# Moving weight splits and a root on VectorE, and one rounding step to ScalarE, in a fused RNN, mixture-of-experts and modulated-projection kernel

## Chip, cores and metric

One core of one Trainium2 chip runs the whole kernel. The metric is the device time of one launch in microseconds (us): the median over several runs. All inputs and outputs are float32 and lie in HBM.

## The reference, cut to what matters

The input x has 32 sequences of 32 tokens with 128 features, so 1024 tokens; cond is 32 rows of 128. Four layers follow each other, each added to its input:

```python
x = x + rnn0(x, cond)      # h_t = tanh(x_t Wx0 + h_{t-1} Wh0 + b0), 32 steps
x = x + rnn1(x, cond)      # the same with its own weights, on the new x
x = x + moe(x, cond)       # below
x = x + proj(x, cond)      # (x * ys) W3 * rsqrt((ys*ys) (W3*W3) + 1e-8), ys = cond / sqrt(128)

def moe(x, cond):
    w = top2(softmax(gate(mean over tokens of x) * (1 + scale) + shift))   # scale, shift from cond
    out = gelu(x SW1 + sb1) SW2 + sb2                                      # the shared expert
    for e in range(4):                                                     # experts, 128 -> 512 -> 128
        out += w[:, e] * mask[e] * (gelu(x EW1[e] + eb1[e]) EW2[e] + eb2[e])
```

Expert 1 leaves the middle third of the tokens out, expert 2 the first third.

## The kernel before, in words

Activations lie transposed: features on the 128 partitions, tokens as columns, in the order of time step and then sequence. The five engines run five instruction lists of their own, written out by hand and tied by semaphores. Each engine works strictly through its own list, so an instruction that waits holds up all that stands behind it in its list.

TensorE (PE), ScalarE (ACT) and VectorE (DVE) each loop over the same counter s, called a step, from 0 to 112 (ALL_STEPS = 113). What an engine does in step s, and in which order, is set in its loop: lines 761 to 803 for PE, 336 to 349 for ACT, 567 to 615 for DVE.

- Steps 0 to 31 run layer one, one time step each: PE multiplies, ACT takes the tanh (L307), PE needs it for the next step. Steps 6 to 37 run layer two in the same way (PE L671 and L677, ACT L311), six steps behind (LAG).
- From step 11 on the experts run beside it. The work is cut into 12 units (UNITS, line 25): an expert and a range of time steps. Each unit has four blocks of 128 hidden features, so there are 48 blocks k. Block k's first product ("up", 128 to 512, L700 to L702) stands on PE in step 11 + 2k, its second ("down", L725 to L727) in step 18 + 2k, which is seven steps later. Units 0 and 1 (blocks 0 to 7) use plain float32 products. From block 8 on each operand is split into a rounded part and a remainder (hi and lo), and three products stand for one.
- Between up and down, block k passes ACT and DVE, both in step 11 + 2k of their lists. ACT takes the gelu (L321). Then the result is rounded to hid_hi, and DVE subtracts to get hid_lo (L465), which releases down. Who rounds depends on the constant PSUM_FROM = 15: below it ACT writes the gelu to SBUF and DVE rounds (L461); from it on ACT leaves the gelu in PSUM and rounds it itself (L326), after a wait for its own gelu.
- With the gelu left in PSUM, the bank is free for up(k+4) only when DVE has made hid_lo (lines 690 to 694).
- DVE also splits the expert weights, once per expert: split_up (L380, L382) and split_down (L387, L389), each a rounding copy and a subtraction of 128x512. They stand in the steps that SPLIT_STEP gives (line 47). Within a step they come before that step's hidden split, and before gate_ranks, gate_exp and the unit ends.
- The experts' first steps are: expert 3 up in step 35 and down in 42, expert 1 in 51 and 58, expert 0 (late units) in 59 and 66, expert 2 in 75 and 82.
- DVE sums layer two's results for the gate (x2_quad, every fourth step, the last in step 37; gate_sums in step 38). PE makes the gate's logits in step 43 (L795) and must wait for gate_sums. DVE's gate arithmetic follows in steps 44, 47, 50 and 53, and PE spreads the weights in step 62 (L799). From then on GpSimd (POOL) weights and adds the units' results (L272 to L291); before, it has nothing to do there. A unit's end on DVE (L494) stands in step 18 + 2k of the unit's last block.
- The projection's root (demod) is made by DVE in steps 7 to 10: sum plus epsilon, a guess by integer arithmetic (L418, L419) and three Newton steps of three chained instructions (L423 to L425). It is read first by last_layer (L559), whose PE part stands in step 101. PE's small product for the gate's scale and shift, in step 14, writes the PSUM bank that the sum is read from, and waits for the guess.

Of the kernel before, what the change touches and what calls it, by code (L numbers as in the profile page):

```python
# [5 lines left out]
B, T, D, H, E = 32, 32, 128, 512, 4  # L6
# [6 lines left out]
EPS = 1e-8  # L13
SHARED = E
# [23 lines left out]
GATE_END = GATE_SPREAD + 1  # L38
# [5 lines left out]

X_CHUNKS = [(0, 1, 0, None), (1, 2, 1, 1), (2, 4, 2, 3), (4, 8, 0, 5)]
SPLIT_ORDER = [SHARED, 3, 1, 0, 2]
SPLIT_STEP = {SHARED: (12, 14), 3: (18, 20), 1: (24, 26), 0: (28, 30), 2: (32, 34)}


WARM_START, WARM_WAIT = 7, 2  # L50
WARM_STEP = [2] * 2 + [1] * 14
SMALL_END = FILL0 + 2 * AHEAD + 1
PSUM_FROM = 15
PLAIN_UNITS = 2
PLAIN = PLAIN_UNITS * NB


NEWTON = 3


def build(nc, x, cond, wx0, wh0, b0, wx1, wh1, b1, gate_w, gate_b, time_w, time_b,
          ew1, eb1, ew2, eb2, sw1, sb1, sw2, sb2, w3, out):
    f32, f32r, i32, bf16 = mybir.dt.float32, mybir.dt.float32r, mybir.dt.int32, mybir.dt.bfloat16
    ALU, ACT, AX = mybir.AluOpType, mybir.ActivationFunctionType, mybir.AxisListType
    ctx = ExitStack()
    with ctx:
# [3 lines left out]
        def sem(name):  # L70
            return ctx.enter_context(nc.semaphore(name))
# [39 lines left out]
        s_eps = sb("s_eps", [P, D])  # L111
# [23 lines left out]
        y_ps = [bank(f"y_ps{i}") for i in range(2)]  # L135
# [15 lines left out]
        x_ps, xT_ready = sem("x_ps"), sem("xT_ready")  # L151
        list_ps, bias_col_ready = sem("list_ps"), sem("bias_col_ready")
        sig_tanh, silu_ready, mod_ps = sem("sig_tanh"), sem("silu_ready"), sem("mod_ps")
        demod_in, demod_ps, demod_ready = sem("demod_in"), sem("demod_ps"), sem("demod_ready")
        prep, mod_ready = sem("prep"), sem("mod_ready")
        pre1_ready, pre2_ready, tanh1_done, tanh2_done = (sem(n) for n in ("pre1_ready", "pre2_ready", "tanh1_done", "tanh2_done"))
        x1_ready, x2_sum, x2_top, x2_ready = sem("x1_ready"), sem("x2_sum"), sem("x2_top"), sem("x2_ready")
# [25 lines left out]
        def gelu_out(k, n):  # L183
            return hid[:, k % HB, 0:n] if k < PSUM_FROM else hid_ps[k % HPS][:, 0:n]

# [12 lines left out]
        def x1_at(s):  # L198
            return s // G if s < T and s % G == G - 1 else None
# [98 lines left out]
        def _(act):  # L298
# [14 lines left out]
            def gelu(k):  # L313
                e, j, _, n = block(k)
                act.wait_ge(hid_mm, k + 1)
                if HB <= k < PSUM_FROM:
                    if k - HB < PLAIN:
                        act.wait_ge(down_done, k - HB + 1)
                    else:
                        act.wait_ge(hid_ready, k - HB - PLAIN + 1)  # L320
                nc.scalar.activation(gelu_out(k, n), hid_ps[k % HPS][:, 0:n], ACT.Gelu_apprx_tanh,  # L321
                                     bias=bias_col[:, e * NB + j:e * NB + j + 1]).then_inc(hid_act, 1)
                if k >= PSUM_FROM:
                    act.wait_ge(hid_act, k + 1)
# [30 lines left out]
        def _(dve):  # L355
# [17 lines left out]
            def chained(ins):  # L373
                preps[0] += 1
                ins.then_inc(prep, 1)
                dve.wait_ge(prep, preps[0])
# [31 lines left out]
            def mod_out():  # L408
                dve.wait_ge(mod_ps, 1)
                chained(nc.vector.tensor_tensor(mod[:], y_ps[1][0:B, 0:2 * E], timeb_sb[:], ALU.add))  # L410
                nc.vector.tensor_scalar(mod[:, 0:E], mod[:, 0:E], 1.0, None, ALU.add).then_inc(mod_ready, 1)

            def demod_guess():

                dve.wait_ge(demod_ps, 1)
                chained(nc.vector.tensor_scalar(s_eps[:], y_ps[1][:, 0:D], EPS, None, ALU.add))
                half = newton[:, 0, :].bitcast(i32)
                chained(nc.vector.tensor_scalar(half, s_eps[:].bitcast(i32), 1, None, ALU.logical_shift_right))  # L418
                nc.vector.tensor_scalar(demod[:].bitcast(i32), half, -1.0, float(0x5F3759DF), ALU.mult, ALU.add).then_inc(demod_ready, 1)  # L419

            def demod_newton(i):
                dve.wait_ge(demod_ready, i + 1)
                chained(nc.vector.tensor_tensor(newton[:, 0, :], demod[:], demod[:], ALU.mult))  # L423
                chained(nc.vector.scalar_tensor_tensor(newton[:, 1, :], newton[:, 0, :], -0.5, s_eps[:], ALU.mult, ALU.mult))
                nc.vector.scalar_tensor_tensor(demod[:], newton[:, 1, :], 1.5, demod[:], ALU.add, ALU.mult).then_inc(demod_ready, 1)  # L425
# [27 lines left out]
            def hidden_split(k):  # L453
# [4 lines left out]
                if k >= HB:  # L458
                    dve.wait_ge(down_done, k - HB + 1)
                if k < PSUM_FROM:  # L460
                    nc.vector.tensor_copy(hid_hi[:, k % HB, 0:n], gelu_out(k, n)).then_inc(hid_top, 1)  # L461
# [105 lines left out]
            for s in range(ALL_STEPS):  # L567
                if s < STEPS:
                    if x1_at(s) is not None:
                        x1_piece(x1_at(s))  # L570
                    if x2_at(s) is not None:
                        x2_quad(x2_at(s))
                for c, (_, _, _, at) in enumerate(X_CHUNKS):
                    if s == at:
                        tokens_out(c)
                if s == 6:
                    dve.wait_ge(list_ps, 1)
                    nc.vector.tensor_copy(bias_col[:], hid_ps[3][:, 64:64 + NROWS]).then_inc(bias_col_ready, 1)
                if s == 3:
                    demod_inputs()  # L580
                if s == 7:
                    demod_guess()
                if s in range(8, 8 + NEWTON):
                    demod_newton(s - 8)
                if s == 11:
                    gate_inputs()
                if s == 15:
                    mod_out()
                for e in SPLIT_ORDER:
                    if SPLIT_STEP[e][0] == s:  # L590
                        split_up(e)
                    if SPLIT_STEP[e][1] == s:
                        split_down(e)
                if slot(s)[0] is not None:
                    hidden_split(slot(s)[0])
                if unit_end(s) in shared_units:
                    shared_unit(unit_end(s))
                if unit_end(s) in late_units:
                    late_unit(unit_end(s))
                if s == GATE_STEP - 1:  # L600
                    gate_sums()
                if s == GATE_LOGITS + 1:
                    gate_logits()
                if s == GATE_LOGITS + 4:
                    gate_ranks()
                if s == GATE_LOGITS + 7:
                    gate_exp()
                if s == GATE_LOGITS + 10:
                    gate_weights()
                if s == GATE_SPREAD:  # L610
                    dve.wait_ge(wbc_ps, 1)
                    nc.vector.tensor_copy(w_bc[:].rearrange("p e b -> p (e b)"), rnn_ps[1][:, 0:E * B]).then_inc(w_ready, 1)  # L612
                for g, (_, _, _, before) in enumerate(GROUPS):
                    if s == (ALL_STEPS - before if g < len(GROUPS) - 1 else ALL_STEPS - 1):
                        last_layer(g)

        @blk.tensor
        def _(pe):
# [142 lines left out]
            for s in range(ALL_STEPS):  # L761
                if s < T:
                    recurrent_one(s)
                if LAG <= s < STEPS:
                    recurrent_two(s - LAG)
                for c, (_, _, _, at) in enumerate(X_CHUNKS):
                    if s == at:
                        tokens_in(c)
                if s < len(WARM_STEP):
                    if s == SMALL_END:  # L770
                        pe.wait_ge(mod_ready, 1)
                    keep_warm(WARM_STEP[s], y_ps[0] if s < SMALL_END else y_ps[1])
                if s == 6:

                    pe.wait_ge(list_in, 64)
                    nc.tensor.transpose(hid_ps[3][:, 64:64 + NROWS], bias_list[:], ident[0:NROWS, 0:NROWS]).then_inc(list_ps, 1)
                if s == 14:
                    pe.wait_ge(demod_ready, 1)
                    pe.wait_ge(silu_ready, 3)
                    nc.tensor.matmul(y_ps[1][0:B, 0:2 * E], sig[:, 2, :], timew_sb[:], start=True, stop=True).then_inc(mod_ps, 1)  # L780
                if s == 6:
                    pe.wait_ge(demod_in, 2)
                    nc.tensor.matmul(y_ps[1][:, 0:D], ys_sq[:].rearrange("p t b -> p (t b)"), w3_sq[:],
                                     start=True, stop=True).then_inc(demod_ps, 1)
                if s == FILL0:
                    pe.wait_ge(bias_col_ready, 1)
                up_block, down_block = slot(s)
                if up_block is not None:
                    up(up_block)
                if down_block is not None:  # L790
                    down(down_block)
                if s == GATE_LOGITS:
                    pe.wait_ge(agg_ready, 3)
                    for c in range(3):
                        last = nc.tensor.matmul(rnn_ps[0][0:B, 0:E], agg[:, c, :], gatew_sb[:, c, :], start=c == 0, stop=c == 2)  # L795
                    last.then_inc(logit_ps, 1)
                if s == GATE_SPREAD:
                    pe.wait_ge(diag_ready, 1)
                    nc.tensor.matmul(rnn_ps[1][:, 0:E * B], ones[:], w_diag[:].rearrange("p e b -> p (e b)"),  # L799
                                     start=True, stop=True).then_inc(wbc_ps, 1)  # L800
                for g, (_, _, _, before) in enumerate(GROUPS):
                    if s == ALL_STEPS - before:
                        last_layer(g)
# [25 lines left out]
```

## Time and profile before

| what | us |
|---|---|
| median of 3 runs (lowest to highest) | 95.11 (94.83 to 95.38) |
| the profiled execution's own time | 95.6 |
| its span in the trace | 93.8 |
| PE busy, DVE busy, ACT busy, POOL busy | 86.6, 64.1, 60.3, 18.7 |

The span runs from the first to the last instruction that the profiler saw; about 1.8 us of the execution's time lie around it. A busy PE is not a PE at its peak, since matmuls overlap and their ends are modelled; the start times of its instructions, one after the other, are what to read. Times in rows are in us from the start of the span.

### The profile page before, as it was taken

How to read it: one execution, taken by the hardware profiler on the slowest of the kernel's cores; microseconds unless marked ns; L12 is line 12 of the kernel's file. 1: busy time of each engine (PE TensorE's matmuls, PEld its weight loads, DVE VectorE, ACT ScalarE, POOL GpSimd, SP SyncE). 2: the span in 40 equal slices, each digit the busy share in tenths (PEclk: the TensorE clock that was granted, in tenths of full speed). 3: DMA queues.
4: the chain of work that ended last, by engine and by line, in shares of the span. 5: the costliest groups of instructions: out<-in, count | busy, mean ns of one | idle time of the engine just before them, and what ended most of it. 6: DMA issues, size and time to landing. Idle time of an engine off the chain costs nothing.

```text
span 93.8 us, 1627 instructions
## 1 busy us (share of the span) xinstructions
PE 86.6 (92%) x515; PEld 71.9 (77%) x515; DVE 64.1 (68%) x177; ACT 60.3 (64%) x150; POOL 18.7 (20%) x33
## 2 busy tenths in 40 slices
PE   5999999999999999999899999999999999999710
PEld 1365777888999996878688888888888899999700
DVE  0012648996967999999996799673864848778330
ACT  0413346767776777655768998898989989944000
POOL 4880000000000000000000000099250505663200
PEclk9999999999999999999999999999999999999995
DMA  0586999200000000000000000000000000000221
GB/s 11 166 199 148 257 335 328 64 0 0 3 0 3 0 7 0 0 0 0 0 0 0 0 0 7 0 0 0 3 0 0 0 0 0 7 3 23 81 72 48
DMA packets 6246, 4.14 MB, mean 44 GB/s; under 512 B 515, under 2 KB 5566, under 8 KB 6238
## 3 DMA queue, kind: packets, MB, share of 16 engines
q1 hardware_dynamic: 5862, 3.82, 14.4%
q0 software_dynamic: 192, 0.14, 0.6%
q10 hardware_dynamic: 184, 0.08, 0.3%
q8 instruction: 4, 0.07, 0.2%
q14 instruction: 4, 0.03, 0.1%
HBM read 3.52 MB, written 0.52 MB: 43 GB/s over the span
## 4 chain that ended last, share of the span: by engine, by line
PE 85%; DVE 4%; ACT 3%; issue 1%; POOLq 1%; POOL 1%; DVEq 0%
PE y_ps L621 8%; PE hid_ps L700 8%; PE rnn_ps L660 8%; PE hid_ps L702 8%; PE hid_ps L701 7%; PE y_ps L725 7%; PE y_ps L727 7%; PE y_ps L726 7%; PE rnn_ps L677 7%; PE hid_ps L698 3%; PE y_ps L721 3%; PE rnn_ps L654 3%; PE rnn_ps L671 3%; PE rnn_ps L739 2%; ACT hid L321 1%
## 5 line engine op out<-in xcount | busy, mean ns | idle before, releaser
L465 DVE TENSOR_TENSOR hid_lo<-hid_ps,hid_hi 128x512 fp32r<-128x512 f32 (+4 forms) x33 | 18.7, 575 | 10.1 <-ACT hid_hi L326 9.8
L321 ACT ACTIVATE hid_ps<-hid_ps,bias_col 128x512 f32<-128x512 f32 (+4 forms) x33 | 18.8, 570 | 4.6 <-PE hid_ps L702 3.2
L326 ACT ACTIVATE hid_hi<-hid_ps 128x512 fp32r<-128x512 f32 (+4 forms) x33 | 16.7, 508 | 1.0
L307 ACT ACTIVATE h<-rnn_ps,cond_col 128x32 f32<-128x32 f32 x32 | 9.1, 285 | 11.0 <-PE rnn_ps L660 10.9
L700 PE MATMUL hid_ps<-x_hi,up_hi 128*128 128x512 f32 (+4 forms) x40 | 14.5, 363 | 0.0
L725 PE MATMUL y_ps<-hid_hi,dn_hi 128*128 128x512 f32 (+4 forms) x40 | 14.5, 363 | 0.0
L701 PE MATMUL hid_ps<-x_lo,up_hi 128*128 128x512 f32 (+4 forms) x40 | 14.1, 352 | 0.0
L702 PE MATMUL hid_ps<-x_hi,up_lo 128*128 128x512 f32 (+4 forms) x40 | 14.1, 352 | 0.0
L726 PE MATMUL y_ps<-hid_hi,dn_lo 128*128 128x512 f32 (+4 forms) x40 | 14.0, 351 | 0.0
L727 PE MATMUL y_ps<-hid_lo,dn_hi 128*128 128x512 f32 (+4 forms) x40 | 14.0, 350 | 0.0
L660 PEld LDWEIGHTS rnn_ps<-h,wh_sb 128*128 128x128 f32 x64 | 10.2, 194 | 3.5 <-ACT h L307 2.7
L677 PE MATMUL rnn_ps<-h,wh_sb 128*128 128x32 f32 x64 | 11.7, 265 | 0.4 <-ACT h L311 0.4
L660 PE MATMUL rnn_ps<-h,wh_sb 128*128 128x32 f32 x64 | 11.3, 259 | 0.5 <-ACT h L307 0.5
L621 PE MATMUL y_ps<-warm_src 128*128 128x512 bf16 x27 | 10.7, 462 | 1.1 <-DVE warm_src L356 1.1
L272 POOL TENSOR_TENSOR w_ys<-w_bc,ysT 128x32 f32<-128x32 f32 x1 | 0.3, 256 | 54.1 <-DVE w_bc L612 54.1
L677 PEld LDWEIGHTS rnn_ps<-h,wh_sb 128*128 128x128 f32 x64 | 9.7, 190 | 1.6 <-ACT h L311 1.2
L321 ACT ACTIVATE hid<-hid_ps,bias_col 128x128 f32<-128x128 f32 (+3 forms) x15 | 7.8, 517 | 4.3 <-PE hid_ps L702 2.8
L311 ACT ACTIVATE h<-rnn_ps,cond_col 128x32 f32<-128x32 f32 x32 | 9.2, 286 | 1.8 <-PE rnn_ps L677 1.5
L267 POOL TENSOR_TENSOR mix<-mix,wy 128x512 f32<-128x512 f32 (+3 forms) x6 | 6.5, 1080 | 12.6 <-DVE wy L494 9.2
L700 PEld LDWEIGHTS hid_ps<-x_hi,up_hi 128*128 128x128 f32 x40 | 7.5, 188 | 1.0
L725 PEld LDWEIGHTS y_ps<-hid_hi,dn_hi 128*128 128x128 f32 x40 | 7.5, 189 | 0.9
L701 PEld LDWEIGHTS hid_ps<-x_lo,up_hi 128*128 128x128 f32 x40 | 7.5, 188 | 0.9
(128 smaller groups left out, 135.2 us busy)
## 6 DMA issues: line engine op xcount, KB each, us to landing
up_raw<-in_L_cond_ew SPq DMA_DIRECT2D x4, 256.0 KB, 5.4
dn_raw<-in_L_cond_ew SPq DMA_DIRECT2D x4, 256.0 KB, 5.6
out<-o_sb SPq DMA_DIRECT2D x7, 64.0 KB
x_tok<-in_x SPq DMA_DIRECT2D x4, 96.0 KB, 2.8
up_raw<-in_L_cond_sw SPq DMA_DIRECT2D x1, 256.0 KB, 2.7
dn_raw<-in_L_cond_sw SPq DMA_DIRECT2D x1, 256.0 KB, 3.2
x_tok<-in_x SPq DMA_DIRECT2D x2, 64.0 KB
wh_sb<-in_L_cond_Wh SPq DMA_DIRECT2D x2, 64.0 KB, 2.8
```

The source lines that it names most:

```text
L321: nc.scalar.activation(gelu_out(k, n), hid_ps[k % HPS][:, 0:n], ACT.Gelu_apprx_tanh, bias=bias_col[:, e * NB + j:e * NB + j + 1]).then_inc ...
L326: nc.scalar.activation(hid_hi[:, k % HB, 0:n], gelu_out(k, n), ACT.Identity).then_inc(hid_top_act, 1)
L465: nc.vector.tensor_tensor(hid_lo[:, k % HB, 0:n], gelu_out(k, n), hid_hi[:, k % HB, 0:n].bitcast(f32), ALU.subtract).then_inc(hid_ready, 1)
L621: nc.tensor.matmul(into[:].rearrange("p (r c) -> p r c", c=P), warm_src[:], warm_src[:].rearrange("p (r c) -> p r c", r=1).broadcast_to([P ...
L660: nc.tensor.matmul(rnn_view(0)[:, t % G, :], wh0_sb[:], h1[:, t, :], start=False, stop=True, skip_group_check=True).then_inc(pre1_ready, 1)
L677: nc.tensor.matmul(rnn_view(1)[:, t % G, :], wh1_sb[:], h2[:, t, :], start=False, stop=True, skip_group_check=True).then_inc(pre2_ready, 1)
L700: nc.tensor.matmul(o, up_hi[:, e, w], x2_hi[:, c0:c0 + n], start=True, stop=False)
L701: nc.tensor.matmul(o, up_hi[:, e, w], x2_lo[:, c0:c0 + n], start=False, stop=False)
L702: nc.tensor.matmul(o, up_lo[:, e, w], x2_hi[:, c0:c0 + n], start=False, stop=True).then_inc(hid_mm, 1)
L725: nc.tensor.matmul(o, dn_hi[:, e, j, :], h_hi, start=j == 0, stop=False)
L726: nc.tensor.matmul(o, dn_lo[:, e, j, :], h_hi, start=False, stop=False)
L727: last = nc.tensor.matmul(o, dn_hi[:, e, j, :], h_lo, start=False, stop=j == NB - 1)
```

## The change

It alters five things. SPLIT_STEP moves expert 3's splits from steps 18 and 20 to 20 and 24, expert 1's from 24 and 26 to 36 and 40, expert 0's from 28 and 30 to 47 and 50, and expert 2's from 32 and 34 to 66 and 70. PSUM_FROM goes from 15 to 12, so that blocks 12 to 14 leave their gelu in PSUM and ACT rounds them. The sum plus epsilon of the root stays in step 7 with a semaphore of its own (eps_ready). The guess moves to step 67 (ROOT_STEP), the Newton steps to 69, 71 and 73. PE's small product in step 14 waits for eps_ready in place of the guess.

```diff
-SPLIT_STEP = {SHARED: (12, 14), 3: (18, 20), 1: (24, 26), 0: (28, 30), 2: (32, 34)}
+SPLIT_STEP = {SHARED: (12, 14), 3: (20, 24), 1: (36, 40), 0: (47, 50), 2: (66, 70)}
...
-PSUM_FROM = 15
+PSUM_FROM = 12
...
 NEWTON = 3
+DEMOD_SUM = 7
+ROOT_STEP = GATE_END + 4
...
+            def demod_sum():
+                dve.wait_ge(demod_ps, 1)
+                nc.vector.tensor_scalar(s_eps[:], y_ps[1][:, 0:D], EPS, None, ALU.add).then_inc(eps_ready, 1)
+
             def demod_guess():
-
-                dve.wait_ge(demod_ps, 1)
-                chained(nc.vector.tensor_scalar(s_eps[:], y_ps[1][:, 0:D], EPS, None, ALU.add))
+                dve.wait_ge(eps_ready, 1)
                 half = newton[:, 0, :].bitcast(i32)
...
-                if s == 7:
+                if s == DEMOD_SUM:
+                    demod_sum()
+                if s == ROOT_STEP:
                     demod_guess()
-                if s in range(8, 8 + NEWTON):
-                    demod_newton(s - 8)
+                for i in range(NEWTON):
+                    if s == ROOT_STEP + 2 + 2 * i:
+                        demod_newton(i)
...
                 if s == 14:
-                    pe.wait_ge(demod_ready, 1)
+                    pe.wait_ge(eps_ready, 1)
                     pe.wait_ge(silu_ready, 3)
```

## Rows read from the trace of the kernel before

**Rows 1.** The page's engine line: busy us, share of the span, instructions.

```profile
PE 86.6 (92%) x515; PEld 71.9 (77%) x515; DVE 64.1 (68%) x177; ACT 60.3 (64%) x150; POOL 18.7 (20%) x33
```

**Rows 2.** The page's chain of work that ended last, share of the span by engine.

```profile
PE 85%; DVE 4%; ACT 3%; issue 1%; POOLq 1%; POOL 1%; DVEq 0%
```

**Rows 3.** Waits: who waited for whom, us in total, times, longest.

```profile
PEld rnn_ps L795 <- DVE agg L503: 0.7, 1, 0.7
```

**Rows 4.** Timeline of PE around step 43: start, us, what [idle before <- releaser].

```profile
46.06 0.39 PE L702 MATMUL hid_ps<-x_hi,up_lo 128*128 128x512 f32 x1
46.69 0.35 PE L795 MATMUL rnn_ps<-gatew_sb,agg 128*32 128x4 f32 x6 [0.24 <-DVE agg L503]
```

**Rows 5.** Timeline of ACT: gelu of block 12, the tanh behind it; a rounding.

```profile
40.51 0.69 ACT L321 ACTIVATE hid<-hid_ps,bias_col 128x512 f32<-128x512 f32 x1 [0.50 <-PE hid_ps L702]
41.10 0.28 ACT L311 ACTIVATE h<-rnn_ps,cond_col 128x32 f32<-128x32 f32 x1
...
51.08 0.60 ACT L326 ACTIVATE hid_hi<-hid_ps 128x512 fp32r<-128x512 f32 x1
51.57 0.68 ACT L332 ACTIVATE y_sb<-y_ps,bias_col 128x512 f32<-128x512 f32 x1
```

**Rows 6.** Timeline of DVE, steps 34 to 51.

```profile
41.48 0.42 DVE L387 CAST dn_hi<-dn_raw 128x512 fp32r<-128x512 f32 x1
...
42.54 0.42 DVE L461 CAST hid_hi<-hid 128x512 fp32r<-128x512 f32 x1
43.00 0.69 DVE L465 TENSOR_TENSOR hid_lo<-hid,hid_hi 128x512 fp32r<-128x512 f32 x1
43.60 0.28 DVE L440 TENSOR_TENSOR x2T<-x1T,h 128x128 f32<-128x128 f32 x1
...
45.61 0.69 DVE L465 TENSOR_TENSOR hid_lo<-hid,hid_hi 128x512 fp32r<-128x512 f32 x1
...
51.81 0.69 DVE L465 TENSOR_TENSOR hid_lo<-hid_ps,hid_hi 128x512 fp32r<-128x512 f32 x1 [0.94 <-ACT hid_hi L326]
...
55.11 0.89 DVE L465 TENSOR_TENSOR hid_lo<-hid_ps,hid_hi 128x320 fp32r<-128x320 f32 x2
```

**Rows 7.** Timeline of PE: the first down of expert 1, block 20.

```profile
55.79 0.34 PE L725 MATMUL y_ps<-hid_hi,dn_hi 128*128 128x320 f32 x1
```

**Rows 8.** Timeline of DVE: the root's guess and a Newton step.

```profile
13.71 0.23 DVE L418 TENSOR_SCALAR newton<-s_eps 128x128 int32<-128x128 int32 x1
...
14.23 0.29 DVE L423 TENSOR_TENSOR newton<-demod 128x128 f32<-128x128 f32 x1
...
17.03 0.29 DVE L423 TENSOR_TENSOR newton<-demod 128x128 f32<-128x128 f32 x1
...
17.89 0.28 DVE L431 TENSOR_TENSOR x1T<-xT,h 128x128 f32<-128x128 f32 x1
```

**Rows 9.** Busy time of DVE in a stretch, 61 to 70 us.

```profile
61.00:70.00 9.00, 5.70 (x9) 1.00 0.00 1
```

**Rows 10.** Timeline of DVE in that stretch: hid_lo of block 27, end of unit 6.

```profile
62.66 0.69 DVE L465 TENSOR_TENSOR hid_lo<-hid_ps,hid_hi 128x512 fp32r<-128x512 f32 x1
...
67.39 0.74 DVE L494 SCALAR_TENSOR_TENSOR wy<-y_ps,bias_col,w_bc 128x512 f32<-128x512 f32 x1
```

**Rows 11.** Timeline of PE: the first down matmul of blocks 28 and 31.

```profile
66.56 0.39 PE L725 MATMUL y_ps<-hid_hi,dn_hi 128*128 128x512 f32 x1
...
70.73 0.39 PE L725 MATMUL y_ps<-hid_hi,dn_hi 128*128 128x512 f32 x1
```

**Rows 12.** Timeline of POOL beside it.

```profile
62.61 1.30 POOL L278 TENSOR_TENSOR y_sb<-y_sb,w_bc 128x512 f32<-128x512 f32 x1
63.98 1.29 POOL L267 TENSOR_TENSOR mix<-mix,y_sb 128x512 f32<-128x512 f32 x1
65.36 0.87 POOL L267 TENSOR_TENSOR mix<-mix,wy 128x320 f32<-128x320 f32 x1
```

**Rows 13.** Timeline of DVE: a copy of 512 columns from PSUM.

```profile
11.11 0.69 DVE L369 COPY xT<-hid_ps 128x512 f32<-128x512 f32 x1 [0.76 <-PE hid_ps L643]
```

More of the change, by code:

```diff
@@ L153, in build @@
         sig_tanh, silu_ready, mod_ps = sem("sig_tanh"), sem("silu_ready"), sem("mod_ps")
-        demod_in, demod_ps, demod_ready = sem("demod_in"), sem("demod_ps"), sem("demod_ready")
+        demod_in, demod_ps, eps_ready, demod_ready = sem("demod_in"), sem("demod_ps"), sem("eps_ready"), sem("demod_ready")
         prep, mod_ready = sem("prep"), sem("mod_ready")
```

## The prediction, as it was made before the changed kernel was run

> **What bounds the kernel now.** I began with the page's engine line: PE is busy for 92% of the span and DVE for 68% [rows 1]. The chain of work that ended last gives PE 85% and DVE 4% [rows 2]. So a gain must shorten PE's list or a wait in it, and a loss needs only one new wait there. The list of waits holds a single place where PE's list stood for DVE: the gate's logits, step 43, which wait for gate_sums [rows 3]. The timeline gives its price [rows 4]. PE's last up matmul starts at 46.06, and a matmul of that size leaves room for the next after 0.23 us (the spacing of its neighbours, L700 and L701), so L795 could have started at 46.29; it started at 46.69. The wait costs **0.40 us**, and it is all that relief on DVE alone can give back. Everything else that PE waits for is ACT's tanh in the recurrence and POOL at the very end.
>
> **The change, part by part.** All sums are against the profiled execution (95.6 us, span 93.8); the median of the runs shown is 0.49 below it, and the result is moved by that much.
>
> *Splits and root taken out of steps 7 to 34.* Six weight splits and the root leave DVE's list there. PE waited for none of what stood behind them, so this gives nothing by itself; expert 3's splits, moved by two and four steps, are needed only in steps 35 and 42, over ten steps later, and cost nothing. The step-14 product now waits for an earlier instruction than before: nothing. No DMA moves, no wait of SP or POOL is altered, and the moved splits wait for loads that have landed long before.
>
> *ACT rounds blocks 12 to 14.* In step 35 ACT's list has the gelu of block 12, and right behind it the tanh of step 36, for which PE waits. The gelu starts at 40.51 and the tanh at 41.10 [rows 5]. Now a rounding stands between: it can start when the gelu has ended (40.51 + 0.69 = 41.20), lasts 0.60, and the next instruction starts 0.49 after it (51.08 to 51.57 in the same rows). The tanh comes at 41.69, **0.59 us** later, and PE's list with it. Blocks 13 and 14 come after the last tanh and are hidden: ACT then has about 1.2 us of work per block, less than PE's pitch of 1.39 worked out below. PE reaches the gate 0.59 later, at 46.88. DVE's sums must be ready by then; next, DVE.
>
> *DVE from step 35 to step 51.* DVE can subtract block 12 only when ACT's rounding has ended (41.80) and 0.13 us have passed, as at 51.08 + 0.60 to 51.81 [rows 5, 6]: at 41.93. Expert 1's split_up stands behind it, so DVE idles until then. A hid_lo occupies DVE for 0.60 (43.00 to 43.60), a split for 1.06 (41.48 to 42.54), a rounding of its own for 0.46 (42.54 to 43.00) [rows 6]. So the last x2_quad begins at 41.93 + 0.60 + 1.06 = 43.59, just where it began before (43.60), and hid_lo of block 13 at 45.61 - 0.46 = 45.15. The gate's sums behind it are done by 46.2, before 46.88: the 0.40 us wait at the gate is gone. PE is now 0.59 - 0.40 = 0.19 us late.
>
> From there DVE had no idle time but the 0.94 us before 51.81 until hid_lo of block 20 at 55.11 [rows 6]. In this stretch one more rounding goes (block 14, 0.46), and three splits come in (expert 1 down in step 40, expert 0 in steps 47 and 50), 3 x 1.06 = 3.18. They fill the 0.94. Block 20's hid_lo starts at 45.15 + (55.11 - 45.61) - 0.46 + 3.18 - 0.94 = 56.43 and ends about 0.48 later (two take 0.89), at 56.91. Down of block 20 is due in PE's list at 55.79 + 0.19 = 55.98 [rows 7]. PE must wait until about 56.95. Measured against before, all from here on is **1.15 us late** (0.19 included): the wait has moved from the gate to the first down of expert 1. Behind it DVE catches up, since units 5 and 6 leave it gaps, and the gate's spread in step 62 comes 1.15 later with PE.
>
> *DVE from step 65 to step 73.* Between 61 and 70 us DVE is busy for 5.70 of 9.00 [rows 9], about 0.8 us free in each PE pitch. Now come into four pitches: split_up of expert 2 (1.06), the guess (13.71 to 14.23, 0.52), three Newton steps (17.03 to 17.89, 0.86 each) [rows 8], and split_down (1.06): 5.2 us. The pitch is (70.73 - 66.56) / 3 = 1.39 [rows 11]; down of blocks 28, 29, 30, 31 is due at 67.71, 69.10, 70.49, 71.88. With every operation at its own length: hid_lo 27 starts at 62.66 + 1.15 = 63.81 [rows 10], then split_up 64.41, guess 65.47, hid_lo 28 at 65.99, Newton 66.59, hid_lo 29 at 67.45, split_down 68.05, Newton 69.11, hid_lo 30 at 69.97 to 70.66, unit 6's end 70.57 for 0.74 [rows 10], Newton 71.31, hid_lo 31 at 72.17 to 72.86. Blocks 28 and 29 are in time; PE waits 0.23 us for block 30 and 0.81 for block 31, together **1.04 us**.
>
> *DVE and POOL on SBUF at the same time.* Before, splits and root ran while POOL had nothing to do. Now they run beside POOL's weighting and adding, which move with the gate to 63.76, 65.13 and 66.51 [rows 12]. No row shows such a pair. The lower bound is no cost: hid_lo 27 ran beside POOL's 62.61 row in its usual 0.69 [rows 10, 12]; a gain has no mechanism. The upper bound is that DVE waits for a whole POOL operation (1.29 or 0.87 us [rows 12]) before each instruction that meets one. The row without cost is no close relative, though: hid_lo there reads one operand from PSUM. The moved instructions read SBUF alone, and differently: a cast of 512 columns from SBUF takes 0.42 [rows 6] where a copy of 512 from PSUM takes 0.69 [rows 13], so it must draw on SBUF by more than one path. I take a value between the bounds: a moved group waits out the POOL operation that is running, and POOL then waits for the group. Split_up waits for the operation that ends at 65.06 (0.65 us), hid_lo 28 is still in time; POOL's next runs from 66.6 to 67.9 and holds the Newton step by 0.66, so hid_lo 29 ends 69.45 and PE waits 0.41; the third holds split_down by 0.27, hid_lo 30 ends 72.24 (PE waits 1.40), hid_lo 31 ends 74.44 (0.81). Together 2.62 in place of 1.04.
>
> The root is read in step 101, some 9 us after its new place: no wait. The tail follows PE, as POOL's last adds hang on PE's last units.
>
> The sum: 95.6 + 1.15 + 2.62 = 99.4 on the profiled execution, **98.9 us** as a median.
>
> **Rivals.** *No cost beside POOL.* For it: hid_lo beside POOL [rows 10, 12]. Then 95.11 + 1.15 + 1.04 = 97.3 us.
>
> *Turn by turn.* DVE and POOL take turns instruction by instruction: the cast of split_up at 65.06, POOL 1.29, the subtraction, POOL 0.87, the guess; hid_lo 28 ends 69.58 (PE waits 1.93), block 29 0.07, block 30 1.13; unit 6's end releases a POOL addition of 1.29 into the last Newton step, block 31 2.10. That is 5.23 and 95.11 + 1.15 + 5.23 = 101.5 us. For it: chained DVE instructions leave a gap of some 0.03 us (13.71 + 0.23 to the next start), in which a waiting POOL can begin. Against it: no row. The Trainium skill (SBUF — State Buffer, "Who interferes with whom") says that VectorE and GpSimd share one port pair of SBUF, taken whole for an instruction by whichever starts first, by VectorE's casts and by its instructions with two SBUF inputs; by that rule 101.5 would be the likelier end, by the rows alone 97.3.
>
> *Not slower.* The splits fit. Place: hid_lo 20. Price: PE keeps only the 0.40 it gains at the gate, if ACT's tanh is not delayed either, so 94.7 us. It decides if DVE reaches block 20 before 55.98, about 0.9 us sooner than by my walk, and if block 31's 0.81 also disappears. For it: DVE has 3.3 us free between 61 and 70 [rows 9]. Against: from 45.15 to 55.11 there is one gap, and it is counted.
>
> **Chances and range.** The forecast 0.32, no cost 0.28, turn by turn 0.25, not slower 0.10 (of these 0.03 faster), anything else 0.05. A measurement of this kernel can tell about 0.5%, 0.48 us, from no change. So faster 0.03, within 0.5% 0.08, slower 0.89. The range reaches from somewhat below the no-cost case (each DVE walk may be 0.3 us off) to the turn-by-turn case: 96.6 to 101.8.
>
> **What would show it.** The wait of L795 for agg is gone from the list of waits. ACT's second tanh behind block 12's gelu starts about 1.2 us after that gelu. PE's first L725 of 320 columns waits for DVE's hid_lo and starts near 57.0. New waits of PE for hid_lo of blocks 30 and 31 stand around 71 to 75 us. The casts and subtractions of expert 2, or POOL's rows beside them, start late or last longer than 0.42, 0.69 and 1.29: that decides among forecast and first two rivals. I am wrong if PE has no wait for DVE behind 50 us, or if PE's granted clock falls around the new waits, which is in no term.

## The result, and the profile after

The changed kernel takes 100.70 us (median of 4 runs, 100.41 to 101.12); the kernel before took 95.25 in the 4 runs beside it (94.83 to 95.58). The ratio is 1.058, with an interval of 1.053 to 1.062: slower by 5.45 us. The profiled execution took 100.41, its span is 98.6.

The page of the changed kernel, the engine line, the chain's shares and the granted clock of PE in 40 slices:

```profile
PE 86.8 (88%) x515; PEld 71.1 (72%) x515; DVE 66.2 (67%) x174; ACT 61.9 (63%) x153; POOL 19.1 (19%) x33
...
PE 55%; DVE 24%; ACT 7%; issue 4%; DMA 3%; ACTq 1%; POOLq 1%; POOL 1%; DVEq 0%
...
PEclk9999999999999999999999999999999999999996
```

PE works as long as before [rows 1], but the span has grown, and DVE holds 24% of the chain that ended last in place of 4% [rows 2]. The granted clock stays at the upper of its two levels (2.4 GHz) until the last slice, when PE's list is over, so it is no part of the loss. What PE waits for is in the list of waits (us in total, times, longest):

```profile
PE y_ps L732 <- DVE hid_lo L469: 4.0, 4, 1.5
PEld y_ps L732 <- DVE hid_lo L469: 3.4, 3, 1.9
```

The gate's wait for agg [rows 3] is gone from the list. In its place down (L732, L725 before) waits four times for the subtraction that makes hid_lo. The two lines count much of the same time, once on PE and once on its weight load, so they are not added. The timeline of PE shows the four places; shown are the first down matmul of blocks 8, 20, 28, 29, 30, 31 and 47, and the gate's logits (L802, L795 before):

```profile
38.22 0.42 PE L732 MATMUL y_ps<-hid_hi,dn_hi 128*128 128x384 f32 x1
...
46.51 0.35 PE L802 MATMUL rnn_ps<-gatew_sb,agg 128*32 128x4 f32 x6
...
56.49 0.39 PE L732 MATMUL y_ps<-hid_hi,dn_hi 128*128 128x320 f32 x1 [0.70 <-DVE hid_lo L469]
...
68.44 0.47 PE L732 MATMUL y_ps<-hid_hi,dn_hi 128*128 128x512 f32 x1 [1.01 <-DVE hid_lo L469]
...
69.92 0.39 PE L732 MATMUL y_ps<-hid_hi,dn_hi 128*128 128x512 f32 x1
...
72.31 0.50 PE L732 MATMUL y_ps<-hid_hi,dn_hi 128*128 128x512 f32 x1 [0.84 <-DVE hid_lo L469]
...
75.46 0.50 PE L732 MATMUL y_ps<-hid_hi,dn_hi 128*128 128x512 f32 x1 [1.49 <-DVE hid_lo L469]
...
91.12 0.27 PE L732 MATMUL y_ps<-hid_hi,dn_hi 128*128 128x192 f32 x1
```

How far a run has got by block 8 differs by up to 0.8 us among the traces of this case. So I count from the first down of block 8 in each trace, and subtract what the kernel before needs from there. These are its rows for blocks 8, 29, 30 and 47; blocks 20, 28 and 31 stand in [rows 7, 11]:

```profile
38.67 0.42 PE L725 MATMUL y_ps<-hid_hi,dn_hi 128*128 128x384 f32 x1
...
67.95 0.39 PE L725 MATMUL y_ps<-hid_hi,dn_hi 128*128 128x512 f32 x1
69.34 0.39 PE L725 MATMUL y_ps<-hid_hi,dn_hi 128*128 128x512 f32 x1
...
86.28 0.27 PE L725 MATMUL y_ps<-hid_hi,dn_hi 128*128 128x192 f32 x1
```

For block 20 that is (56.49 - 38.22) - (55.79 - 38.67) = 1.15 us late. In the same way block 28 is 2.33 late, block 29 2.42, block 30 3.42, block 31 5.18, and block 47, the last, 5.29. So nearly all of the loss falls into two places: **1.15 us by block 20**, and **4.03 us more by block 31** (1.18, 0.09, 1.00 and 1.76 at the four blocks).

What DVE did ahead of the second place, from the subtraction for block 27 (63.38) to the one for block 31 (74.72, four subtractions in one row), by its timeline:

```profile
63.38 0.69 DVE L469 TENSOR_TENSOR hid_lo<-hid_ps,hid_hi 128x512 fp32r<-128x512 f32 x1
63.98 0.93 DVE L382 CAST up_hi<-up_raw 128x512 fp32r<-128x512 f32 x1
64.95 1.66 DVE L384 TENSOR_TENSOR up_lo<-up_raw,up_hi 128x512 fp32r<-128x512 f32 x1
66.54 0.89 DVE L422 TENSOR_SCALAR newton<-s_eps 128x128 int32<-128x128 int32 x1
67.46 0.23 DVE L423 TENSOR_SCALAR demod<-newton 128x128 int32<-128x128 int32 x1
67.61 0.68 DVE L469 TENSOR_TENSOR hid_lo<-hid_ps,hid_hi 128x512 fp32r<-128x512 f32 x1
...
69.66 0.42 DVE L389 CAST dn_hi<-dn_raw 128x512 fp32r<-128x512 f32 x1
70.11 0.69 DVE L391 TENSOR_TENSOR dn_lo<-dn_raw,dn_hi 128x512 fp32r<-128x512 f32 x1
...
73.15 1.33 DVE L428 SCALAR_TENSOR_TENSOR newton<-newton,s_eps 128x128 f32<-128x128 f32 x1
74.52 0.29 DVE L429 SCALAR_TENSOR_TENSOR demod<-newton,demod 128x128 f32<-128x128 f32 x1
74.72 2.48 DVE L469 TENSOR_TENSOR hid_lo<-hid_ps,hid_hi 128x512 fp32r<-128x512 f32 x4
```

And POOL's timeline in the same stretch:

```profile
63.33 1.30 POOL L280 TENSOR_TENSOR y_sb<-y_sb,w_bc 128x512 f32<-128x512 f32 x1
64.71 1.35 POOL L269 TENSOR_TENSOR mix<-mix,y_sb 128x512 f32<-128x512 f32 x1
66.14 1.21 POOL L269 TENSOR_TENSOR mix<-mix,wy 128x320 f32<-128x320 f32 x1
73.05 1.28 POOL L269 TENSOR_TENSOR mix<-mix,wy 128x512 f32<-128x512 f32 x1 [5.70 <-DVE wy L498]
```

DVE has no idle time here that the trace records, yet four of its rows are far too long. The cast of split_up takes 0.93 where the same instruction takes 0.42 at 69.66; its subtraction 1.66 against 0.69 at 70.11; the guess's first instruction (L422) 0.89 against 0.23 [rows 8]; the last Newton step's second instruction (L428) 1.33 against 0.29. Each long row lies across one POOL row, and the instruction's own length, counted back from its end, begins as that POOL row ends: the subtraction's work begins at 64.95 + 1.66 - 0.69 = 65.92, POOL's addition ends at 64.71 + 1.35 = 66.06. The excess is 0.51 + 0.97 + 0.66 + 1.04 = **3.18 us**. It doesn't appear as idle time: the rows themselves contain the wait.

### The profile page after: what moved, and what is told of

Same layout as the page of the kernel before. It is cut to its first block, busy times and chain, and to the rows that moved or that the text cites. A ratio compares the mean times of both kernels' runs of the same rounds, so it can differ in the third digit from the quotient of the medians.

```text
span 98.6 us, 1627 instructions
## 1 busy us (share of the span) xinstructions
PE 86.8 (88%) x515; PEld 71.1 (72%) x515; DVE 66.2 (67%) x174; ACT 61.9 (63%) x153; POOL 19.1 (19%) x33
## 4 chain that ended last, share of the span: by engine, by line
PE 55%; DVE 24%; ACT 7%; issue 4%; DMA 3%; ACTq 1%; POOLq 1%; POOL 1%; DVEq 0%
DVE hid_lo L469 8%; PE rnn_ps L667 7%; PE rnn_ps L684 7%; PE hid_ps L707 4%; PE y_ps L628 4%; PE hid_ps L709 4%; PE hid_ps L708 4%; PE y_ps L732 4%; PE hid_ps L705 3%; ACT hid_ps L323 3%; PE y_ps L734 3%; PE y_ps L733 3%; PE y_ps L728 3%; DMA cond_tok<-in_L_cond_b 3%; PE rnn_ps L678 2%
## 5 line engine op out<-in xcount | busy, mean ns | idle before, releaser
L323 ACT ACTIVATE hid_ps<-hid_ps,bias_col 128x512 f32<-128x512 f32 (+4 forms) x36 | 20.8, 578 | 9.9 <-PE hid_ps L709 8.7
L469 DVE TENSOR_TENSOR hid_lo<-hid_ps,hid_hi 128x512 fp32r<-128x512 f32 (+4 forms) x36 | 20.5, 583 | 7.4 <-ACT hid_hi L328 7.3
L328 ACT ACTIVATE hid_hi<-hid_ps 128x512 fp32r<-128x512 f32 (+4 forms) x36 | 18.5, 515 | 1.1
L732 PE MATMUL y_ps<-hid_hi,dn_hi 128*128 128x512 f32 (+4 forms) x40 | 14.9, 372 | 4.0 <-DVE hid_lo L469 4.0
L732 PEld LDWEIGHTS y_ps<-hid_hi,dn_hi 128*128 128x128 f32 x40 | 7.5, 189 | 6.3 <-DVE hid_lo L469 3.4
L734 PEld LDWEIGHTS y_ps<-hid_lo,dn_hi 128*128 128x128 f32 x40 | 7.5, 188 | 0.9
```

Source lines behind the costliest of these rows:

```text
L328: nc.scalar.activation(hid_hi[:, k % HB, 0:n], gelu_out(k, n), ACT.Identity).then_inc(hid_top_act, 1)
L469: nc.vector.tensor_tensor(hid_lo[:, k % HB, 0:n], gelu_out(k, n), hid_hi[:, k % HB, 0:n].bitcast(f32), ALU.subtract).then_inc(hid_ready, 1)
L732: nc.tensor.matmul(o, dn_hi[:, e, j, :], h_hi, start=j == 0, stop=False)
L734: last = nc.tensor.matmul(o, dn_hi[:, e, j, :], h_lo, start=False, stop=j == NB - 1)
```

## The experiments

Eight kernels, in two sets. The kernel before ran beside each: 95.28 us in the first set, 95.19 in the second. "Late" always means the count from block 8 above. My theory was that two loads stand one behind the other, one on DVE before block 20, one on DVE and POOL before block 31.

**Undo the late part alone.** From the changed kernel, expert 2's splits and the root go back to where they were:

```diff
-SPLIT_ORDER = [SHARED, 3, 1, 0, 2]
-SPLIT_STEP = {SHARED: (12, 14), 3: (20, 24), 1: (36, 40), 0: (47, 50), 2: (66, 70)}
+SPLIT_ORDER = [SHARED, 3, 2, 1, 0]
+SPLIT_STEP = {SHARED: (12, 14), 3: (20, 24), 1: (36, 40), 0: (47, 50), 2: (28, 30)}
...
-ROOT_STEP = GATE_END + 4
+ROOT_STEP = 7
...
-                    if s == ROOT_STEP + 2 + 2 * i:
+                    if s == ROOT_STEP + 1 + i:
```

> The changed kernel with its late part undone: expert 2's splits in steps 28 and 30, the root in steps 7 to 10; the splits of experts 1 and 0 (36, 40, 47, 50) and ACT's rounding from block 12 stay. Theory (two separate new waits): only the wait for block 20 is left, so before plus 1.15, about 96.4 us, and PE's L732 for block 20 starts about 1.1 us late. Rival (all of the loss comes from VectorE beside GpSimd): about 95.3 us.

It took 96.53 us, ratio 1.012 (1.008 to 1.016). Block 20 is 1.14 late, block 31 1.17, so nothing is added behind block 20. In its list of waits one is left where there were four:

```profile
PE y_ps L732 <- DVE hid_lo L469: 0.7, 1, 0.7
```

The late part costs some 4 us, and the part before block 20 costs its 1.15 by itself: the early loss stays.

**Undo the middle part alone.** Experts 1 and 0 go back to steps before the recurrence's end; expert 2 and the root stay late:

```diff
-SPLIT_STEP = {SHARED: (12, 14), 3: (20, 24), 1: (36, 40), 0: (47, 50), 2: (66, 70)}
+SPLIT_STEP = {SHARED: (12, 14), 3: (20, 24), 1: (26, 28), 0: (30, 32), 2: (66, 70)}
```

> The changed kernel with its middle part undone: experts 1 and 0 split in steps 26, 28, 30, 32; expert 2's splits and the root stay behind the gate, ACT rounds from block 12. Theory: no wait for block 20, the gate's wait gone (PE 0.19 us late by ACT's rounding), the late waits as in the changed kernel (about 4.0 us): 99.4 us. Rival (the late waits only grow out of VectorE's lateness in the middle): 97 us or less.

It took 99.57 us, ratio 1.045 (1.039 to 1.051). Block 20 is only 0.27 late and doesn't wait; block 31 is 4.24 late, so 3.97 come in the late part, as in the changed kernel (4.03). The two losses add up, and the second doesn't depend on the first.

**Shorten POOL.** In the changed kernel POOL weights and adds only the first 32 columns of units 1, 3, 5 and 6; the rest of these units is left out of the sum:

```diff
-                cols = slice(t0 * B, t1 * B)
+                short = u in (1, 3, 5, 6)
+                cols = slice(t0 * B, (t0 + 1) * B if short else t1 * B)
...
-                nc.gpsimd.tensor_tensor(mix[:, cols], mix[:, cols], weighted, ALU.add).then_inc(mix_step, 1)
+                nc.gpsimd.tensor_tensor(mix[:, cols], mix[:, cols], weighted[:, 0:B] if short else weighted, ALU.add).then_inc(mix_step, 1)
...
-                n = (t1 - t0) * B
...
-                y = y_sb[:, i, 0:n]
+                t1 = t0 + 1
+                y = y_sb[:, i, 0:B]
```

> The changed kernel, but GpSimd weights and adds only the first 32 columns of units 1, 3, 5 and 6 (the rest of these units is left out of the sum). VectorE's list is untouched. Theory (VectorE and GpSimd exclude each other on SBUF): the late waits fall to what VectorE's own load makes, about 1.0 us, so 97.4 us, and the casts and subtractions of expert 2 take 0.42 and 0.69 us again. Rival (VectorE's load alone makes the late waits): 100.7 us as before.

It took 97.66 us, ratio 1.025 (1.019 to 1.031). DVE's list is that of the changed kernel, and the four long rows have their own lengths again (lines are one higher here):

```profile
64.45 0.42 DVE L383 CAST up_hi<-up_raw 128x512 fp32r<-128x512 f32 x1
64.90 0.69 DVE L385 TENSOR_TENSOR up_lo<-up_raw,up_hi 128x512 fp32r<-128x512 f32 x1
65.51 0.22 DVE L423 TENSOR_SCALAR newton<-s_eps 128x128 int32<-128x128 int32 x1
...
71.45 0.30 DVE L429 SCALAR_TENSOR_TENSOR newton<-newton,s_eps 128x128 f32<-128x128 f32 x1
```

Block 20 is 1.15 late as before, block 28 1.17, block 30 1.27, block 31 2.00. So DVE's load by itself costs 0.85 us in the late part, and 4.03 - 0.85 = **3.18 us** is POOL: the same 3.18 as the excess of the four long rows. That is the central proof. That the two agree to the last digit is chance (from the middle undone it would be 3.97 - 0.85 = 3.12); that they agree is not. The Trainium skill (SBUF — State Buffer, "Who interferes with whom") says that VectorE's casts and tensor-scalar instructions in a two-port mode, and its instructions with two SBUF inputs, contend with GpSimd for a shared port pair, one blocking the other until its instruction is over. The trace agrees for the cast (0.93 against 0.42), the subtraction (1.66 against 0.69) and the Newton instruction (1.33 against 0.29), and the integer tensor-scalar with one input and 128 columns (0.89 against 0.23; which mode it ran in no row shows); the subtractions for hid_lo, which read one operand from PSUM, keep 0.69 beside POOL (the row at 63.38).

**ACT's rounding from block 13 in place of 12,** in the changed kernel:

```diff
-PSUM_FROM = 12
+PSUM_FROM = 13
```

> The changed kernel with PSUM_FROM 13: VectorE rounds block 12, so the tanh of step 36 is not held up by 0.59 us. Theory (block 20 is set by VectorE's list, the 0.59 us is swallowed there): about 0.2 us less, 100.5 us, since VectorE can start on block 12 only a little earlier. Rival (the held tanh adds its 0.59 us to the end): 100.1 us.

It took 100.44 us, ratio 1.053 (1.047 to 1.060). The time decides nothing between 100.5 and 100.1, as the changed kernel's own runs spread over 0.7 us. The trace says more. The tanh stands right behind the gelu again, 0.58 us after it, and block 13 is 0.32 early in place of 0.27 late; that is the 0.59 of ACT. But block 20 is still 0.91 late, against 1.15. Most of what ACT gives back is swallowed: DVE now has a rounding more before block 20 (0.46), and PE meets the same late subtraction.

**ACT's rounding alone, from block 12,** in the kernel before:

```diff
-PSUM_FROM = 15
+PSUM_FROM = 12
```

> The kernel before with PSUM_FROM 12 alone. Theory: the tanh of step 36 comes 0.59 us late, the gate's wait of 0.40 us goes: about 0.2 us more, 95.45 us; in the trace the tanh starts about 1.2 us after block 12's gelu and L795 waits for nothing. Rival (the rounding is hidden and the gate's wait is saved): 94.85 us.

It took 95.49 us, ratio 1.002 (0.999 to 1.005): no change that can be told. Its trace has both halves of the sum: no wait of L795 for agg, block 13 0.28 late, block 20 0.29, block 47 0.24. The 0.59 of ACT less the wait at the gate leaves about a quarter of a microsecond.

**ACT's rounding alone, from block 13,** in the kernel before:

```diff
-PSUM_FROM = 15
+PSUM_FROM = 13
```

> The kernel before with PSUM_FROM 13 alone: ScalarE rounds blocks 13 and 14, whose gelus come after the last tanh. Theory: VectorE is 0.46 us earlier at the gate's sums, the gate's wait of 0.40 us goes and nothing takes its place: 94.85 us. Rival (the wait only moves to the next block): 95.25 us.

It took 94.94 us, ratio 0.998 (0.995 to 1.001). By time that isn't clear of no change. By the trace, block 13 is 0.32 early and block 47 0.36 early: the wait at the gate shrinks, and the tanh isn't touched. The last up matmul starts at 45.53 and the logits at 45.85, which is 0.09 more than the 0.23 that such a matmul takes up; before it was 0.40 more. It is the best version found, by a third of a microsecond that only the trace shows.

**Expert 2's splits alone,** late, in the kernel before:

```diff
-SPLIT_STEP = {SHARED: (12, 14), 3: (18, 20), 1: (24, 26), 0: (28, 30), 2: (32, 34)}
+SPLIT_STEP = {SHARED: (12, 14), 3: (18, 20), 1: (24, 26), 0: (28, 30), 2: (66, 70)}
```

> The kernel before with expert 2's splits alone moved to steps 66 and 70. Theory: the cast and the subtraction of split_up still last about 0.9 and 1.7 us beside GpSimd, but without the root VectorE's free time takes that; the gate's wait goes: about 94.9 us. Rival (what VectorE waits for GpSimd, some 1.5 us, falls on the path by itself): 96 us or more.

It took 95.12 us, ratio 0.998 (0.995 to 1.001): no change that can be told. The trace shows block 20 0.31 early, as the wait at the gate shrinks here too, and block 31 0.18 early. The list of waits names no wait of down for DVE. The long rows are there all the same:

```profile
62.22 0.92 DVE L380 CAST up_hi<-up_raw 128x512 fp32r<-128x512 f32 x1
63.17 1.67 DVE L382 TENSOR_TENSOR up_lo<-up_raw,up_hi 128x512 fp32r<-128x512 f32 x1
64.77 1.28 DVE L465 TENSOR_TENSOR hid_lo<-hid_ps,hid_hi 128x512 fp32r<-128x512 f32 x2
```

So 1.48 us of waiting for POOL cost next to nothing here, as DVE catches up with two subtractions in a row. Between blocks 20 and 31 PE falls behind by 0.13 us, at blocks 28 and 29.

**The root alone,** late: the changed kernel with the splits and PSUM_FROM of the kernel before.

```diff
-SPLIT_STEP = {SHARED: (12, 14), 3: (20, 24), 1: (36, 40), 0: (47, 50), 2: (66, 70)}
+SPLIT_STEP = {SHARED: (12, 14), 3: (18, 20), 1: (24, 26), 0: (28, 30), 2: (32, 34)}
...
-PSUM_FROM = 12
+PSUM_FROM = 15
```

> The kernel before with the root's guess and Newton steps alone moved to steps 67 to 73. Theory: the guess and the first Newton step wait for GpSimd but are absorbed; the last Newton step meets the addition that unit 6's end releases (about 1.0 us) and makes TensorE wait about 1.6 us for block 31: about 96.8 us. Rival (the root fits VectorE's free time): 95.25 us.

It took 96.80 us, ratio 1.016 (1.011 to 1.020). Block 30 is on time, block 31 1.55 late. Four of its rows contain a wait, though not the same four as with the splits (own lengths 0.23, 0.23, 0.29, 0.29):

```profile
63.05 0.72 DVE L422 TENSOR_SCALAR newton<-s_eps 128x128 int32<-128x128 int32 x1
63.80 1.33 DVE L423 TENSOR_SCALAR demod<-newton 128x128 int32<-128x128 int32 x1
...
65.66 0.50 DVE L427 TENSOR_TENSOR newton<-demod 128x128 f32<-128x128 f32 x1
...
69.76 1.33 DVE L428 SCALAR_TENSOR_TENSOR newton<-newton,s_eps 128x128 f32<-128x128 f32 x1
```

The excess is 0.49 + 1.10 + 0.21 + 1.04 = 2.84 us.

**One balance for all of them.** Between blocks 20 and 31 the splits alone cost 0.13, the root alone 1.55, both together 4.03. That isn't a contradiction. Take what is put into DVE's list before block 31: the splits 2 x 1.06 = 2.12 us, the root 0.52 + 3 x 0.86 = 3.10 (the prediction's own lengths), and the waits for POOL that the rows contain. Subtract by how much PE then falls behind in this stretch:

| kernel | work put in | waits for POOL | PE loses | absorbed |
|---|---|---|---|---|
| changed | 5.22 | 3.18 | 4.03 | 4.37 |
| middle undone | 5.22 | 3.18 | 3.97 | 4.43 |
| POOL shortened | 5.22 | 0 | 0.85 | 4.37 |
| root alone | 3.10 | 2.84 | 1.55 | 4.39 |
| splits alone | 2.12 | 1.48 | 0.13 | 3.47 |

The stretch takes up **about 4.4 us**, and all beyond it is lost one for one. This figure is worked out after the runs and not tried in one of its own, but four kernels give it within 0.06 (that the changed kernel and the shortened POOL agree is the 3.18 of above once more). The fifth stays below it and still loses 0.13: blocks 28 and 29 come early in the stretch, before all of DVE's free time in it. So the balance must also hold at each block on the way.

## Why the prediction was right or wrong, point by point

- *The wait at the gate goes.* Right: L795's wait for agg is in neither the changed kernel's list nor that of ACT's rounding alone.
- *ACT's rounding delays the tanh by 0.59, so that PE is 0.19 late after the gate.* Right within 0.1. ACT's timeline of the changed kernel, gelu, rounding and tanh:

```profile
40.05 0.66 ACT L323 ACTIVATE hid_ps<-hid_ps,bias_col 128x512 f32<-128x512 f32 x1 [0.49 <-PE hid_ps L709]
40.75 0.60 ACT L328 ACTIVATE hid_hi<-hid_ps 128x512 fp32r<-128x512 f32 x1
41.24 0.28 ACT L313 ACTIVATE h<-rnn_ps,cond_col 128x32 f32<-128x32 f32 x1
```

  The tanh starts 1.19 us after the gelu, before it was 0.59 [rows 5]. Block 12, ahead of the gate, is 0.58 late and block 13, behind it, 0.27: the gate gave back 0.31 and not 0.40, for its logits keep 0.09 us of delay (as with ACT's rounding from block 13 alone).
- *DVE brings block 20's first down 1.15 us late.* Right, 1.15, and the walk along DVE's list carries it: with the middle splits back, 0.27 is left. That it is exact is in part luck. The subtraction for block 20 stands here in the changed kernel:

```profile
55.85 0.89 DVE L469 TENSOR_TENSOR hid_lo<-hid_ps,hid_hi 128x320 fp32r<-128x320 f32 x2
```

  Counted from block 8 (38.67 - 38.22 = 0.45 to add), it starts at 56.30, which is 0.13 sooner than the 56.43 of the walk. Down starts some 0.16 behind the end of its own half of the row (56.49 against about 56.33), where the walk has 0.04 (56.95 against 56.91). Two small errors cancel.
- *DVE's load alone costs 1.04 in the late part.* Nearly: 0.85, with POOL shortened.
- *DVE and POOL on SBUF cost 1.58 more (2.62 together).* **This is the step that failed, in its size.** The mechanism, DVE standing still while POOL holds the memory, is there, but the late part measured 4.03 and not 2.62, and DVE's waits for POOL 3.18 and not 1.58. Of the missing 1.60, the larger part is a POOL operation that my walk left out: the addition that unit 6's end releases (POOL's row at 73.05). The walk lets the last Newton step run at its own length there, and its row at 73.15 holds 1.04 us of waiting. Only the turn-by-turn rival had this meeting. The other 0.56 lie in the three waits before it, 0.51 + 0.97 + 0.66 = 2.14, where the walk has 0.65 + 0.66 + 0.27 = 1.58. I had a moved group wait once and then run through, with POOL waiting for it. In fact the two take turns instruction by instruction: the cast, POOL's addition, the subtraction, POOL's next addition, the guess. That is the turn-by-turn rival, which I gave 0.25 against 0.32, and the measured 100.7 lies nearer to its 101.5 than to the 98.9 of the forecast. PE's losses stand at its blocks: 1.18, 0.09, 1.00 and 1.76 where it has 1.93, 0.07, 1.13 and 2.10.

  Its 5.23 is too high in its turn, mostly at block 28 (0.75). It lets DVE wait until POOL's row ends, and gives POOL a whole row between two instructions of DVE. The rows show DVE at work 0.14 us sooner (65.92 against 66.06, and at the guess 66.54 + 0.89 - 0.23 = 67.20 against 66.14 + 1.21 = 67.35). And POOL's row begins before the cast ends (64.71 against 63.98 + 0.93 = 64.91), so that from the end of the cast to the work of the subtraction 1.01 us pass and not 1.29, and from the subtraction's end to the work of the guess 0.59 and not 0.87. Together that is about 0.7 of the 0.75; the differences at blocks 30 and 31 I can't split up by rows.
- *A plain slip:* "about 0.8 us free in each PE pitch". From 3.3 us free in 9.0 and a pitch of 1.39 it is 0.5. It isn't in the sum. Nor is a wait that the reading of the list passed over: PE also waits for DVE once at the start (y_ps for warm_src, 1.1 us), in both kernels alike.
- *Not slower* fell on the middle alone: with the late part undone, the kernel is still 1.2% slower.
- *No cost beside POOL* fell by the four rows: it took hid_lo, with one operand in PSUM, for a relative of instructions that read SBUF alone.
- *Splits, expert 3's move and the step-14 product at nothing:* nothing in the traces speaks against it. PE waits for them nowhere.

The sum of 98.9 for a measured 100.7 is 1.8 us short. Of this 1.41 is the late part (4.03 - 2.62: the 1.60 of POOL, less 0.19 by which DVE's own load cost less than forecast) and 0.11 comes between blocks 31 and 47. Another 0.14 is the median of the kernel before, which was that much higher beside the changed kernel. The last 0.16 lies between the 5.29 of the traces and the 5.45 of the medians, and no row shows its cause.

## What to carry to other kernels

Work moved off a stretch where its engine has time, into one where another engine uses the same memory, is paid at the new place's price: count each instruction, then ask for each whether it meets the other engine there. Before moving work on a near-full engine, walk its list to the next point at which the bound engine waits for it, and compare the time put in with what that stretch can absorb. Two moves that cost little each (0.13 and 1.55 us here) can cost far more together (4.03), so the balance is made for both.

## What the runs showed of the hardware that was not expected

- A wait of DVE for POOL is inside DVE's row, and not idle time before it: 0.42 became 0.93, 0.69 became 1.66, 0.23 became 0.89, 0.29 became 1.33. DVE's busy share thus holds time in which it did nothing. The stretch 61 to 70 us of the changed kernel (length, then PE, PEld, DVE, ACT and POOL) shows DVE busy for 8.04 of 9.00, where it was 5.70 [rows 9]:

```profile
61.00:70.00 9.00, 7.99 (x36) 6.14 (x35) 8.04 (x15) 7.22 (x12) 5.55 (x6) 1.00 0.00 0
```

- POOL suffers less. Beside the same instructions its rows grew from 1.29 to 1.35 and from 0.87 to 1.21 [rows 12]; DVE lost 2.14 us to the same three POOL rows. With the root alone, POOL's rows kept 1.29 and 0.88, and DVE's first three long rows lost 1.80. A POOL row of 512 columns (1.29) is about twice as long as the longest of the moved instructions (0.69) and over four times the shortest (0.29 and less), so here the engine with the short instructions paid.
- An instruction of 128 columns paid as much as one of 512 (1.04 us in the Newton step, 0.97 in the subtraction of split_up): what counted is how long the POOL operation still ran, not the size of the one that waited.
